# Values of four key tiles and their sums in one group on every fourth step of an attention stage

## The chip, the cores and the metric

The kernel runs on one Trainium2 chip, on 8 cores, as the same program with other data on each. A core has TensorE (PE, matrix products; its weight loads are shown apart as PEld), VectorE (DVE), ScalarE (ACT), GpSimd (POOL) and SyncE (SP, which issues DMAs). The engines run side by side and wait for each other by semaphores. The metric is device time in microseconds (us) of the slowest core.

## What is computed

Attention with rotary position codes over 4 sequences of 4096 tokens (width 1024, 16 heads of 64), with a LayerNorm before and a residual after, and then three blocks of two quantized linear layers with low-rank additions:

```python
q = (x @ Wq.T + bq).reshape(b, l, H, HD).transpose(0, 2, 1, 3)   # k, v likewise
q = _apply_rope(q, cos, sin); k = _apply_rope(k, cos, sin)
scores = jnp.einsum('bhsd,bhed->bhse', q, k) * scale
attn = jax.nn.softmax(scores, axis=-1)
out = jnp.einsum('bhse,bhed->bhsd', attn, v)
...
x = x + _L0_attn_ref(_layernorm(x, axis=-1), ...)
x = x + _L0_ffn_ref(_layernorm(x, axis=-1), ...)
```

## The kernel before

Each core takes one sequence's half: 2048 queries against 4096 keys. Three stages follow one another: a first stage normalizes and projects the first pair of heads, the second (`p2_*`, 160 to 1333 us of the profile) is attention, the third is the output projection and the linear layers. Only the second is touched.

The second stage makes 1024 **steps** j: 8 pairs of heads x 4 blocks of 512 queries x 32 key tiles of 128. In the text kt is j modulo 32, the key tile in its block. A step has three parts:

- **scores** (`scores`, L665 and L668, 512 columns each): two matmuls that work side by side, one for each head, into one half of `ps_s`. `ps_s` has two halves, so scores(j) can start once the exponential of step j-2 is done (semaphore `exp_done`).
- **exp** (`p2_act`, L778): ScalarE reads that half of `ps_s` and writes the 128x1024 probabilities to `pp`, a ring of six (`NPB` = 6). On even steps j it also waits (`pd_done`) until the sums of steps j-6 and j-5 have been formed, so that their place in the ring is free.
- **values** (`pv`, L681 and L683): two matmuls side by side that add probabilities times values into `ps_o`; and, once for two steps, the **sums** (L691), four matmuls side by side that add up the rows of `pp` into `ps_d`, the softmax's denominator.

TensorE takes its instructions strictly in the written order: in each step first scores(j+2), then on odd steps the values of j-1 and j and their sums (the first pair of a block one step later, at kt 2), and then what `plan_pair` lays on the step: the projections of the next pair of heads, the **bursts** (L233 for keys and queries, 8 matmuls of 512 columns; L226 for values, 16 of 256 columns), each over five steps s0 to s0+4 with s0 = 0, 6, 12, 18, 24 of a block, and between them at s0+5 (kt 5, 11, 17, 23, 29) a **single**: the selection of the denominators (`select`), a small low-rank product for a weight (`lora`, L710), or a norm for the next pair's bound. Bursts are cut 3, 0, 3, 0, 2 over the five steps (6, 0, 6, 0, 4 for values). Pairs 0 to 5 have 20 bursts or slots of them each, pair 6 has 12, and pair 7 has none, only singles. VectorE evicts each burst's or single's bank of `ps_x` (two banks; semaphore `aux_free`), normalizes the output block at kt 0 to 9 and applies the rotary codes. Before the last five steps of each pair but the last ScalarE also computes the next pair's bias (`bound_bias`).

Of the kernel before, what the change touches and what calls it, by code (L numbers as in the profile page):

```python
# [23 lines left out]
NPB = 6  # L24
# [53 lines left out]
def last_v_use(g):  # L78

    if g == 0:  # L80
        return NFIRST - 8
    return max(u for (_, _, k, a, u) in PLAN[2 * g - 1] if k == "V") + 1
# [9 lines left out]
def build_nc():  # L92
# [23 lines left out]
    with es:  # L116
        def sem(name):
            return es.enter_context(nc.semaphore(name))
# [4 lines left out]
        def sb(stack, name, shape, dt):  # L123
            return stack.enter_context(nc.sbuf_tensor(name, shape, dt))
# [30 lines left out]
        pd_done = sem("pd_done")  # L155
        o_ev = sem("o_ev")
        d_ev = sem("d_ev")
# [18 lines left out]
        ones32 = mats[:, 288:320]  # L176
# [22 lines left out]
        with e_att:  # L199
# [17 lines left out]
            def xbank(u):  # L217
                return ps_x[:, (u % 2) * 512:(u % 2) * 512 + 512]
# [114 lines left out]
            def bound_b(t, u):  # L333
                t.matmul(ps_x[:, (u % 2) * 512:(u % 2) * 512 + 1], onef[0:1, :],
                         mrow[0:1, 6:7], start=True, stop=True).then_inc(aux_full, 1)
# [286 lines left out]
            with e2:  # L622
                pp = sb(e2, "pp", [128, NPB * 1024], BF16)
# [13 lines left out]
                ps_d = e2.enter_context(nc.psum_tensor("ps_d", [128, 512], F32))  # L637
# [14 lines left out]
                def p2_pe(t):  # L652
                    def scores(j):
                        p, qk = j // 128, j % 128
                        qblk, kt = qk // 32, qk % 32
                        if qk == 0 and p > 0:
                            t.wait_ge(rope_done, 6 * (p + 1))
                        if qk == 24 and p == 0:
                            t.wait_ge(rope_done, 6)
                        if j >= 2:  # L660
                            t.wait_ge(exp_done, j - 1)
                        k0 = (p % 2) * T + kt * 128
                        q0 = (p % 2) * OT + qblk * 512
                        o0 = (j % 2) * 1024
                        t.matmul(ps_s[:, o0:o0 + 512], kb[0:64, k0:k0 + 128],  # L665
                                 qb_[0:64, q0:q0 + 512], start=True, stop=True,
                                 tile_position=(0, 0))
                        t.matmul(ps_s[:, o0 + 512:o0 + 1024], kb[64:128, k0:k0 + 128],  # L668
                                 qb_[64:128, q0:q0 + 512], start=True, stop=True,
                                 tile_position=(64, 0)).then_inc(s_done, 1)  # L670

                    def pv(j):
                        p, kt = j // 128, j % 32
                        if kt == 0 and j > 0:
                            t.wait_ge(o_ev, j // 32)
                        if j % 256 == 0 and j > 0:
                            t.wait_ge(aux_free, last_v_use(p // 2))
                        t.wait_ge(exp_done, j + 1)
                        v0 = ((p // 2) % 2) * 8192 + kt * 256 + (p % 2) * 128
                        b0 = (j % NPB) * 1024  # L680
                        t.matmul(ps_o[0:64, :], vb[:, v0:v0 + 64], pp[:, b0:b0 + 512],  # L681
                                 start=(kt == 0), stop=(kt == 31), tile_position=(0, 0))
                        t.matmul(ps_o[64:128, :], vb[:, v0 + 64:v0 + 128],  # L683
                                 pp[:, b0 + 512:b0 + 1024],
                                 start=(kt == 0), stop=(kt == 31), tile_position=(0, 64))
                        if kt % 2 == 1:
                            if kt == 1 and j > 1:
                                t.wait_ge(d_ev, j // 32)
                            a0 = ((j - 1) % NPB) * 1024
                            for i, c0 in enumerate((a0, a0 + 512, b0, b0 + 512)):  # L690
                                ins = t.matmul(ps_d[32 * i:32 * i + 32, :], ones32,  # L691
                                               pp[:, c0:c0 + 512], start=(kt == 1),
                                               stop=(kt == 31), tile_position=(0, 32 * i))
                            ins.then_inc(pd_done, 1)

                    def select(u):
                        t.wait_ge(d_ev, select.n + 1)
                        select.n += 1
                        t.wait_ge(aux_free, u - 1)
                        t.matmul(xbank(u), selm, denb[:], start=True, stop=True  # L700
                                 ).then_inc(aux_full, 1)
                    select.n = 0

                    def lora(u, unit):
                        ci, half = unit // 2, unit % 2
                        i, c = ci // 8, ci % 8
                        r = 32 * (i % 4)
                        t.wait_ge(lab_ld, 32 if i < 4 else 64)
                        t.wait_ge(aux_free, u - 1)
                        t.matmul(xbank(u), lab[r:r + 32, c * 128:(c + 1) * 128],  # L710
                                 lab[r:r + 32, 1024 + half * 512:1536 + half * 512],
                                 start=True, stop=True, tile_position=(r, 0)
                                 ).then_inc(aux_full, 1)

                    scores(0)
                    scores(1)
                    for p in range(NPAIR):
                        for n in range(128):
                            j, kt = p * 128 + n, n % 32
                            if j + 2 < NS:  # L720
                                scores(j + 2)


                            if kt == 2:
                                pv(j - 2)
                                pv(j - 1)
                            elif kt % 2 == 1 and kt > 1:
                                pv(j - 1)
                                pv(j)
                            row = use_at(p, n)  # L730
                            if row is None:
                                continue
                            s0, ns, kind, arg, u = row
                            if n > s0 and kind not in ("K", "Q", "V"):
                                continue
                            if kind == "SEL":
                                select(u)
                            elif kind == "L":
                                lora(u, arg)
                            elif kind in ("NK0", "NK1", "NQ"):  # L740
                                t.wait_ge(sqq_done, 6 * p + 1 +
                                          {"NK0": 2, "NK1": 4, "NQ": 6}[kind])
                                t.wait_ge(aux_free, u - 1)
                                norm_mm(t, u)
                            elif kind == "BT":
                                t.wait_ge(mx_done, p + 2)
                                t.wait_ge(aux_free, u - 1)
                                bound_t(t, u)
                            elif kind == "BB":
                                t.wait_ge(pm_done, p + 2)  # L750
                                t.wait_ge(aux_free, u - 1)
                                bound_b(t, u)
                            else:

                                cuts = (0, 3, 3, 6, 6, 8)
                                m0, m1 = cuts[n - s0], cuts[n - s0 + 1]
                                if kind == "V":
                                    m0, m1 = 2 * m0, 2 * m1
                                w = p // 2 + 1 if kind == "V" else p + 1
                                if n == s0:  # L760
                                    t.wait_ge(aux_free, u - 1)
                                    if kind == "V":
                                        t.wait_ge(wv_ld[w % 2], 16 * (w // 2 + 1))
                                    else:
                                        t.wait_ge(wqk_ld[w % 2], 16 * (w // 2 + 1))
                                for m in range(m0, m1):
                                    proj_mm(t, w, kind, arg, m, u, xbank(u))
                    select(NUSE)
# [740 lines left out]
```

## Time and profile before

| | us |
|---|---|
| median of 3 runs (lowest, highest) | 1920.11 (1918.3, 1920.79) |
| the profiled execution, device time | 1918.74 |
| its span on core 4, the slowest (fastest core: 1907.2) | 1916.9 |
| PE busy, share of the span | 1695.1, 88% |
| ACT busy | 1448.1, 76% |
| DVE busy | 887.9, 46% |
| second stage, first to last exp start | 160.6 to 1331.1 |
| ACT idle ahead of the exps, and of it for scores | 78.0, 55.1 |
| PE idle ahead of the scores, for exps | 49.9 |

Matmuls are pipelined, so a busy PE is not at its peak; the distance from one matmul's start to the next one's says more, and two that work side by side start within 0.01 us. "Idle before" is the time an engine stood still ahead of a row, with what released it.

### The profile page before, as it was taken

What the parts mean: (1) busy time and instruction counts of PE and PEld (TensorE: products, weight loads), DVE (VectorE), ACT (ScalarE), POOL (GpSimd) and SP (SyncE); (2) the same over time, 40 slices, a digit from 0 to 9 for tenths busy, and PEclk for the clock granted to TensorE, in tenths of its full rate; (3) what the DMA queues carried; (4) which work ended last, traced back from release to release, by engine and by line L of the source; (5) the groups of instructions that cost most, each with busy time, mean ns of one, the idle gap of its engine ahead of it and who ended that gap; (6) DMA issues with size and microseconds to landing.
All of it is one profiled execution on the core that took longest, in us unless ns stands there. A gap on an engine that the chain in (4) does not pass through costs nothing. (4 is left out here: it accounts for less than half of the span.)

```text
span 1916.9 us, 32822 instructions; the slowest of 8 cores (1907.2 to 1916.9 us)
## 1 busy us (share of the span) xinstructions
PE 1695.1 (88%) x10850; PEld 622.7 (32%) x10850; DVE 887.9 (46%) x1398; ACT 1448.1 (76%) x1514; POOL 152.5 (8%) x166
## 2 busy tenths in 40 slices
PE   2668999999999999999999998886388999999799
PEld 1443233233233233233233222221133334434333
DVE  3654654643543654653553653533265332332633
ACT  4556999999999999999999999997044854764560
POOL 0010000000000000000000000000242000001600
PEclk9888999999999999999999999999689999999999
DMA  8434212213222322221321221331973011011312
GB/s 252 138 83 83 70 34 66 71 37 76 67 50 54 72 57 51 67 64 35 77 64 26 76 54 49 86 78 47 252 226 126 1 45 44 1 45 67 132 56 121
DMA packets 70334, 148.41 MB, mean 77 GB/s; under 512 B 8864, under 2 KB 29728, under 8 KB 69152
## 3 DMA queue, kind: packets, MB, share of 16 engines
q1 hardware_dynamic: 52640, 111.96, 18.4%
q0 software_dynamic: 17536, 34.36, 9.6%
q8 instruction: 97, 1.59, 0.3%
q14 instruction: 61, 0.50, 0.1%
HBM read 121.91 MB, written 33.55 MB: 81 GB/s over the span
## 5 line engine op out<-in xcount | busy, mean ns | idle before, releaser
L778 ACT ACTIVATE pp<-ps_s,biasM 128x1024 bf16<-128x1024 f32 x1024 | 1089.3, 1114 | 78.0 <-PE ps_s L668 55.1
L665 PE MATMUL ps_s<-qb,kb 64*128 64x512 bf16 x1024 | 393.2, 386 | 55.3 <-ACT pp L778 49.9
L668 PE MATMUL ps_s<-qb,kb 64*128 64x512 bf16 x1024 | 396.0, 388 | 0.0
L681 PE MATMUL ps_o<-pp,vb 128*64 128x512 bf16 x1024 | 318.1, 392 | 0.3 <-DVE oraw L800 0.2
L683 PE MATMUL ps_o<-pp,vb 128*64 128x512 bf16 x1024 | 318.2, 392 | 0.0
L665 PEld LDWEIGHTS ps_s<-qb,kb 64*128 64x128 bf16 x1024 | 94.5, 92 | 344.3 <-issue 343.3
L691 PE MATMUL ps_d<-pp,mats 128*32 128x512 bf16 x2048 | 205.1, 391 | 0.0
L233 PE MATMUL ps_x<-XT,wqk 128*128 128x512 bf16 x712 | 202.8, 390 | 0.8 <-issue 0.7
L1249 PE MATMUL ps_m<-wl,yb 128*128 128x512 bf16 x768 | 182.1, 380 | 0.0
L1220 PE MATMUL ps_m<-hT,wl 128*128 128x512 bf16 x768 | 181.8, 380 | 0.0
L252 DVE TENSOR_SCALAR raw<-ps_x,cols 128x512 bf16<-128x512 f32 x89 | 66.8, 750 | 187.5 <-PE ps_x L233 187.5
L967 POOL DMA_DIRECT2D qc<-qwT_in x96 | 50.7, 528 | 1099.6 <-DVE tS L824 1099.6
L806 DVE RECIPROCAL rec<-ps_x 128x128 f32<-128x128 f32 x128 | 108.6, 911 | 40.9 <-PE ps_x L700 40.3
L226 PE MATMUL ps_x<-wvb,XT 128*128 128x256 bf16 x896 | 124.2, 274 | 0.0
L244 DVE CAST vb<-ps_x 128x512 bf16<-128x512 f32 x56 | 38.7, 691 | 182.7 <-PE ps_x L226 182.3
L1373 DVE TENSOR_TENSOR ysq<-yb 128x512 bf16<-128x512 bf16 x96 | 55.9, 585 | 141.3 <-ACT yb L1306 140.1
L691 PEld LDWEIGHTS ps_d<-pp,mats 128*32 128x32 bf16 x2048 | 52.6, 93 | 211.0 <-issue 211.0
L1306 ACT ACTIVATE yb<-ps_m,cols 128x512 bf16<-128x512 f32 x96 | 64.7, 680 | 59.1 <-PE ps_m L1220 59.1
L681 PEld LDWEIGHTS ps_o<-pp,vb 128*64 128x64 bf16 x1024 | 70.9, 108 | 117.9 <-issue 117.9
L1094 ACT ACTIVATE hT<-ps_u 128x1024 bf16<-128x1024 bf16 x48 | 48.8, 1017 | 75.2 <-PE ps_u L1079 75.1
L1220 PEld LDWEIGHTS ps_m<-hT,wl 128*128 128x128 bf16 x768 | 74.4, 98 | 83.4 <-issue 1.9
L1249 PEld LDWEIGHTS ps_m<-wl,yb 128*128 128x128 bf16 x768 | 68.3, 98 | 83.9 <-issue 15.9
(123 smaller groups left out, 1726.1 us busy)
## 6 DMA issues: line engine op xcount, KB each, us to landing
sc<-sT_in SPq DMA_DIRECT2D x96, 256.0 KB
xt<-x_in SPq DMA_DIRECT2D x32, 512.0 KB, 5.5
swb<-raw SPq DMA_DIRECT2D x192, 64.0 KB, 2.0
qc<-qwT_in POOLq DMA_DIRECT2D x96, 128.0 KB, 4.0
w_bf<-wout SPq DMA_DIRECT2D x48, 256.0 KB, 3.5
wl<-w_bf POOLq DMA_DIRECT2D x6, 2048.0 KB, 8.6
yb<-x_in SPq DMA_DIRECT2D x16, 512.0 KB, 5.5
x2scr<-yb SPq DMA_DIRECT2D x16, 512.0 KB, 3.5
```

Source lines behind the costliest of these rows:

```text
L226: last = t.matmul(bank[:, j * 256:j * 256 + 256], XT[:, c * T + tok:c * T + tok + 128], wvb[:, (p % 2) * 2048 + c * 256:(p % 2) * 2048 + c ...
L233: last = t.matmul(bank, wqk[:, w0:w0 + 128], XT[:, m * T + arg * 512:m * T + arg * 512 + 512], start=(m == 0), stop=(m == 7))
L252: v.tensor_scalar(out=raw[:, c0:c0 + 512], in0=bank, scalar1=(col_bq(p) if kind == "Q" else col_bk(p)), scalar2=None, op0=ALU.add).then_in ...
L665: t.matmul(ps_s[:, o0:o0 + 512], kb[0:64, k0:k0 + 128], qb_[0:64, q0:q0 + 512], start=True, stop=True, tile_position=(0, 0))
L668: t.matmul(ps_s[:, o0 + 512:o0 + 1024], kb[64:128, k0:k0 + 128], qb_[64:128, q0:q0 + 512], start=True, stop=True, tile_position=(64, 0)).t ...
L681: t.matmul(ps_o[0:64, :], vb[:, v0:v0 + 64], pp[:, b0:b0 + 512], start=(kt == 0), stop=(kt == 31), tile_position=(0, 0))
L683: t.matmul(ps_o[64:128, :], vb[:, v0 + 64:v0 + 128], pp[:, b0 + 512:b0 + 1024], start=(kt == 0), stop=(kt == 31), tile_position=(0, 64))
L691: ins = t.matmul(ps_d[32 * i:32 * i + 32, :], ones32, pp[:, c0:c0 + 512], start=(kt == 1), stop=(kt == 31), tile_position=(0, 32 * i))
L778: s.activation(pp[:, (j % NPB) * 1024:(j % NPB) * 1024 + 1024], ps_s[:, (j % 2) * 1024:(j % 2) * 1024 + 1024], AF.Exp, bias=biasM[:, p % 2 ...
L806: ins = v.reciprocal(rec[:, i * 128:(i + 1) * 128], xbank(u)[:, i * 128:(i + 1) * 128])
L1220: ins = t.matmul(ps_m[:, (k % 4) * 512:(k % 4) * 512 + 512], wl[:, c * 1024 + o * 128:c * 1024 + (o + 1) * 128], hT[:, c * 2048 + tb * 512 ...
L1249: t.matmul(ps_m[:, m0:m0 + 512], yb[:, c * 2048 + g * 128: c * 2048 + (g + 1) * 128], wl[:, 8192 + c * 1024 + half * 512: 8192 + c * 1024 ...
```

## The change

On steps with kt modulo 4 equal to 3 TensorE now takes the values of four steps, j-3 to j, and then their two groups of sums, after scores(j+2). The sums' matmuls move from `pv` into a function of their own (`sums`). On the other three steps of four no values are taken. The bursts go to the steps of s0 to s0+4 that are not such group steps (there are always four): two matmuls on each (four for values). The singles stay on their steps, of which kt 11 and kt 23 are group steps; there the single comes after the group. ScalarE's, VectorE's, SyncE's and GpSimd's own orders stay as they are.

```diff
-                        if kt % 2 == 1:
-                            if kt == 1 and j > 1:
-                                t.wait_ge(d_ev, j // 32)
-                            a0 = ((j - 1) % NPB) * 1024
-                            for i, c0 in enumerate((a0, a0 + 512, b0, b0 + 512)):
-                                ins = t.matmul(ps_d[32 * i:32 * i + 32, :], ones32,
...
+                    def sums(j):
+
+                        kt = j % 32
+                        if kt == 1 and j > 1:
+                            t.wait_ge(d_ev, j // 32)
+                        a0, b0 = ((j - 1) % NPB) * 1024, (j % NPB) * 1024
+                        for i, c0 in enumerate((a0, a0 + 512, b0, b0 + 512)):
+                            ins = t.matmul(ps_d[32 * i:32 * i + 32, :], ones32,
+                                           pp[:, c0:c0 + 512], start=(kt == 1),
+                                           stop=(kt == 31), tile_position=(0, 32 * i))
+                        ins.then_inc(pd_done, 1)
...
-                            if kt == 2:
-                                pv(j - 2)
-                                pv(j - 1)
-                            elif kt % 2 == 1 and kt > 1:
-                                pv(j - 1)
-                                pv(j)
+                            if kt % 4 == 3:
+                                for i in range(j - 3, j + 1):
+                                    pv(i)
+                                sums(j - 2)
+                                sums(j)
...
-                                cuts = (0, 3, 3, 6, 6, 8)
-                                m0, m1 = cuts[n - s0], cuts[n - s0 + 1]
+                                free = [i for i in range(s0, s0 + 5) if i % 4 != 3]
+                                if n not in free:
+                                    continue
+                                m0 = 2 * free.index(n)
+                                m1 = m0 + 2
```

On TensorE, steps kt 6 and 7 of a block. Before: a burst's three matmuls, scores, the values of two steps (L681 and L683 twice), their sums, the next scores and burst.

```order
L233 MATMUL ps_x<-XT,wqk 128x512 [waits aux_free,wqk_ld_0]
L233 MATMUL ps_x<-XT,wqk 128x512 x2
L665 MATMUL ps_s<-qb,kb 128x512 [waits exp_done]
L668 MATMUL ps_s<-qb,kb 128x512
L681 MATMUL ps_o<-pp,vb 64x512 [waits exp_done]
L683 MATMUL ps_o<-pp,vb 64x512
L681 MATMUL ps_o<-pp,vb 64x512 [waits exp_done]
L683 MATMUL ps_o<-pp,vb 64x512
L691 MATMUL ps_d<-pp,mats 32x512 x4
L665 MATMUL ps_s<-qb,kb 128x512 [waits exp_done]
```

The same engine and step 7 in the changed kernel (L694 is the sums' new line):

```order
L665 MATMUL ps_s<-qb,kb 128x512 [waits exp_done]
L668 MATMUL ps_s<-qb,kb 128x512
L681 MATMUL ps_o<-pp,vb 64x512 [waits exp_done]
L683 MATMUL ps_o<-pp,vb 64x512
L681 MATMUL ps_o<-pp,vb 64x512 [waits exp_done]
L683 MATMUL ps_o<-pp,vb 64x512
L681 MATMUL ps_o<-pp,vb 64x512 [waits exp_done]
L683 MATMUL ps_o<-pp,vb 64x512
L681 MATMUL ps_o<-pp,vb 64x512 [waits exp_done]
L683 MATMUL ps_o<-pp,vb 64x512
L694 MATMUL ps_d<-pp,mats 32x512 x8
L665 MATMUL ps_s<-qb,kb 128x512 [waits exp_done]
```

Between the two scores there now stand eight value matmuls and eight of the sums, where there were four and four.

On TensorE, the first steps of a block (kt 1 to 3). Before: two scores in a row, then the block's first two values and sums, which wait for the eviction of the last block (`o_ev`, `d_ev`), and a burst behind them.

```order
L665 MATMUL ps_s<-qb,kb 128x512 [waits exp_done]
L668 MATMUL ps_s<-qb,kb 128x512
L665 MATMUL ps_s<-qb,kb 128x512 [waits exp_done]
L668 MATMUL ps_s<-qb,kb 128x512
L681 MATMUL ps_o<-pp,vb 64x512 [waits o_ev,exp_done]
L683 MATMUL ps_o<-pp,vb 64x512
L681 MATMUL ps_o<-pp,vb 64x512 [waits exp_done]
L683 MATMUL ps_o<-pp,vb 64x512
L691 MATMUL ps_d<-pp,mats 32x512 [waits d_ev]
L691 MATMUL ps_d<-pp,mats 32x512 x3
L233 MATMUL ps_x<-XT,wqk 128x512 x3
L665 MATMUL ps_s<-qb,kb 128x512 [waits exp_done]
```

The changed kernel, kt 0 to 3 of the same block:

```order
L233 MATMUL ps_x<-XT,wqk 128x512 [waits aux_free,wqk_ld_0]
L233 MATMUL ps_x<-XT,wqk 128x512
L665 MATMUL ps_s<-qb,kb 128x512 [waits exp_done]
L668 MATMUL ps_s<-qb,kb 128x512
L233 MATMUL ps_x<-XT,wqk 128x512 x2
L665 MATMUL ps_s<-qb,kb 128x512 [waits exp_done]
L668 MATMUL ps_s<-qb,kb 128x512
L233 MATMUL ps_x<-XT,wqk 128x512 x2
L665 MATMUL ps_s<-qb,kb 128x512 [waits exp_done]
L668 MATMUL ps_s<-qb,kb 128x512
L681 MATMUL ps_o<-pp,vb 64x512 [waits o_ev,exp_done]
```

The burst's matmuls moved, two by two, behind each scores of the free steps, and the block's first values moved from kt 2 to kt 3.

## Rows read from the trace of the kernel before

**Rows 1.** Busy time of each engine in pair 1, with granted clock (PEclk).

```profile
310.00:459.00 149.00, 146.16 (x1029) 47.35 (x1027) 75.85 (x112) 137.64 (x133) 6.33 (x12) 1.00 0.24 57
```

**Rows 2.** ACT's exp line: shortest, median, longest ns, first and last start.

```profile
L778 ACT ACTIVATE pp<-ps_s,biasM x1024: 1105/1113/1142, 160.6 to 1331.1; 128x1024 bf16<-128x1024 f32 x171
```

**Rows 3.** Timeline of ACT: start, duration (us), instruction, count, [idle before].

```profile
241.42 3.32 ACT L778 ACTIVATE pp<-ps_s,biasM 128x1024 bf16<-128x1024 f32 x3 [0.59 <-PE ps_s L668]
...
278.57 3.32 ACT L778 ACTIVATE pp<-ps_s,biasM 128x1024 bf16<-128x1024 f32 x3 [0.60 <-PE ps_s L668]
...
310.30 5.13 ACT L778 ACTIVATE pp<-ps_s,biasM 128x1024 bf16<-128x1024 f32 x5 [0.21 <-PE ps_s L668]
...
1191.34 0.19 ACT L346 ACTIVATE pmb<-pmb 128x1 f32<-128x1 f32 x1
...
1192.22 3.12 ACT L778 ACTIVATE pp<-ps_s,biasM 128x1024 bf16<-128x1024 f32 x3 [0.15 <-issue]
1196.28 16.55 ACT L778 ACTIVATE pp<-ps_s,biasM 128x1024 bf16<-128x1024 f32 x16 [0.93 <-PE ps_s L668]
...
1252.93 6.13 ACT L778 ACTIVATE pp<-ps_s,biasM 128x1024 bf16<-128x1024 f32 x6 [0.15 <-PE ps_s L668]
```

**Rows 4.** Timeline of PE in pair 1, the second matmul of each couple left out.

```profile
323.68 0.39 PE L665 MATMUL ps_s<-qb,kb 64*128 64x512 bf16 x1
...
324.00 0.61 PE L233 MATMUL ps_x<-XT,wqk 128*128 128x512 bf16 x2
324.54 0.39 PE L665 MATMUL ps_s<-qb,kb 64*128 64x512 bf16 x1
...
324.86 0.40 PE L681 MATMUL ps_o<-pp,vb 128*64 128x512 bf16 x1
...
325.10 0.38 PE L681 MATMUL ps_o<-pp,vb 128*64 128x512 bf16 x1
...
325.41 0.40 PE L691 MATMUL ps_d<-pp,mats 128*32 128x512 bf16 x4
325.74 0.39 PE L710 MATMUL ps_x<-lab 32*128 32x512 bf16 x1
```

**Rows 5.** Timeline of PE where a norm (L297, shaped as the sums) follows sums.

```profile
710.40 0.40 PE L691 MATMUL ps_d<-pp,mats 128*32 128x512 bf16 x4
710.62 0.39 PE L297 MATMUL ps_x<-sqb,mats 128*32 128x512 bf16 x4
710.95 0.39 PE L665 MATMUL ps_s<-qb,kb 64*128 64x512 bf16 x1
```

**Rows 6.** Timeline of PE and ACT at kt 2 of a block.

```profile
462.11 0.37 PE L665 MATMUL ps_s<-qb,kb 64*128 64x512 bf16 x1 [0.54 <-ACT pp L778]
...
464.09 0.39 PE L665 MATMUL ps_s<-qb,kb 64*128 64x512 bf16 x1
...
464.58 1.11 ACT L778 ACTIVATE pp<-ps_s,biasM 128x1024 bf16<-128x1024 f32 x1 [0.60 <-PE ps_s L668]
```

**Rows 7.** The page's group of the values' weight loads: busy us, mean ns.

```profile
L681 PEld LDWEIGHTS ps_o<-pp,vb 128*64 128x64 bf16 x1024 | 70.9, 108 | 117.9 <-issue 117.9
```

**Rows 8.** Timeline of PE at the end of pair 6, behind a bias of ScalarE.

```profile
1193.48 0.58 PE L665 MATMUL ps_s<-qb,kb 64*128 64x512 bf16 x1 [1.51 <-ACT pp L778]
...
1194.02 0.63 PE L681 MATMUL ps_o<-pp,vb 128*64 128x512 bf16 x1
...
1194.45 0.63 PE L681 MATMUL ps_o<-pp,vb 128*64 128x512 bf16 x1
...
1195.02 0.62 PE L691 MATMUL ps_d<-pp,mats 128*32 128x512 bf16 x4
1195.57 0.60 PE L665 MATMUL ps_s<-qb,kb 64*128 64x512 bf16 x1
```

**Rows 9.** Busy time of each engine there, with PEclk: core 4, then core 0.

```profile
1193.60:1196.80 3.20, 3.20 (x16) 0.62 (x16) 0.30 (x1) 2.27 (x3) 0.53 (x1) 0.50 0.46 164
...
1186.00:1198.00 12.00, 8.89 (x64) 2.57 (x63) 4.36 (x7) 11.41 (x15) 0.53 (x1) 1.00 0.34 83
```

More of the change, by code:

```diff
@@ L685, in pv @@
                                  start=(kt == 0), stop=(kt == 31), tile_position=(0, 64))
-                        if kt % 2 == 1:
-                            if kt == 1 and j > 1:
-                                t.wait_ge(d_ev, j // 32)
-                            a0 = ((j - 1) % NPB) * 1024
-                            for i, c0 in enumerate((a0, a0 + 512, b0, b0 + 512)):
-                                ins = t.matmul(ps_d[32 * i:32 * i + 32, :], ones32,
-                                               pp[:, c0:c0 + 512], start=(kt == 1),
-                                               stop=(kt == 31), tile_position=(0, 32 * i))
-                            ins.then_inc(pd_done, 1)
+                    def sums(j):
[8 more added lines that the diff above has]
+                        ins.then_inc(pd_done, 1)
                     def select(u):
```

## The prediction

> **What bounds the kernel now.** I read the page first, then the busy time by pair, then ACT's timeline for its gaps, and last PE's timeline matmul by matmul. In pair 1 PE is busy 146 of 149 us at a granted clock of 1.00 [rows 1]. ACT is not full: in pair 7, where no bursts stand, six exps take 6.13 us, so with a duration of 1.11 [rows 2] their pitch is (6.13 - 1.11) / 5 = 1.00 us [rows 3]. In pairs 0 to 5 a block of 32 steps takes 278.57 - 241.42 = 37.15 us, 1.16 a step, and the reader sees the gaps "<-PE ps_s" in ACT's rows [rows 3]. So pairs 0 to 5 and much of pair 6 go at PE's pace, and pair 7 nearly at ACT's.
>
> PE's pace is made of distances from start to start. A change of the kind of matmul costs about 0.1: sums to a norm of the same shape is 0.22, while scores to values is 0.32, values to sums 0.31, sums to a single 0.33, norm to scores 0.33 [rows 4, 5]. Values to values is 0.24. A scores with a burst of two behind it is 0.86 to the next scores [rows 4].
>
> **What the change saves on PE.** In a block, before and in pairs 0 to 5: 37.15. After, by PE's work alone: the group step is scores to values 0.32, three more values 3 x 0.24 = 0.72, values to sums 0.31, sums to sums 0.22 (taken from the norm behind sums), sums to scores 0.33: 1.90 between two scores [rows 4, 5]. A block has 8 of these, 15.2; 20 free steps with a burst at 0.86, 17.2; three free steps with a single, about 0.64 each, 1.9; one free step with nothing, 0.2; and two singles behind groups, 0.32 each. That is 35.1, or 2.0 less a block. The Trainium skill ("TensorEngine Tiling", Key Properties) says that changing the tiling mode drains TensorE, and the trace agrees that a change costs 0.1 us; if that rule were the whole matter, the time would be that of the first rival below.
>
> **What it adds: the group stands between two scores, and ACT waits for the second.** Let exp(4g+3) end at time 0. PE then starts scores(4g+5), whose half of ps_s has just come free, 0.15 later (the exp that started at 1192.22 ended at 1193.33, PE's row is at 1193.48) [rows 3, 8]. The group of 1.90 follows, and only behind it scores(4g+6). The exp starts 0.49 after its scores (464.09 to 464.58) [rows 6]. So exp(4g+6) starts at 0.15 + 1.90 + 0.49 = 2.54. ACT has two exps to make meanwhile, and is ready at 2 x 1.00 - 0.11 = 1.89: it stands still for 0.65 more than its pitch, which the trace will show as a gap of 0.54. Then exp(4g+6) and (4g+7) take 1.00 + 1.11 to the latter's end, which is the next time 0. A period of four steps is 0.15 + 1.90 + 0.49 + 2.11 = **4.65**, in every pair, with or without bursts: PE's own work of at most 1.90 + 3 x 0.86 = 4.48 hides in it, since the three free scores are ready before ACT asks for them. The kernel shows this mechanism today at one place: at kt 2 scores that wait for ACT are followed by values, sums and a burst, 1.98 to the next scores, and ACT stands still for 0.60 [rows 6], in each block [rows 3].
>
> What stands on this path: 8 periods of 4.65 are 37.2 a block; the two singles behind groups add 0.32 each (two of eight in a pair are norms, 0.22); the bias ahead of exp(123) of a pair, 1192.22 - 1191.34 = 0.88 [rows 3], falls on the second exp of a period, so all of it counts, seven times. A pair is 4 x 37.2 + 8 x 0.3 + 0.9 = 152.1.
>
> Before and after: pair 0 took 310.30 - 160.57 = 149.7 (its start included) [rows 2, 3], now about 152.5, +2.8. From 310.30, step 128, to 1196.28, step 894, are 766 steps in 886.0 [rows 3], now 766 / 128 x 152.1 = 910.2, +24.2. The last 129 steps, to 1331.1, took 134.8 [rows 2, 3], now 129 / 128 x 151.3 = 152.5, +17.7; the tail has one more group of sums, +0.2. Sum +45, with a steady clock.
>
> **The clock.** At the end of pair 6 PE waits 1.51 us for ACT, and its next matmuls run at half pace: values to values 0.43 in place of 0.24 [rows 8], granted clock 0.50, that is 1.2 GHz and not 2.4; core 0 kept 1.00 in the same stretch [rows 9]. After the change and without bursts (about 52 steps of pair 6, 128 of pair 7: 45 periods) PE issues in a period the group, two scores at once, and in the remaining 2.5 us one scores more, waiting about 1.3 and then 0.8 us. That is as thin as what stood ahead of the fall. A period at the lower clock is: scores to values 0.54, 3 x 0.43, values to sums 0.57, sums to sums 0.43 as the values, sums to scores 0.55, together 3.38; scores to exp 1195.57 to 1196.28, 0.71; so 0.15 + 3.38 + 0.71 + 2.11 = 6.35 [rows 3, 8], 1.7 more than 4.65. Ends: no period falls, 0; all 45 do, +76. Since the lower clock makes PE denser, and the clock rose again behind the dense matmuls of [rows 8] (from 1198 on pair 7's exps of [rows 3] go at their pitch), I take a third, 15 periods, +26. In pairs 0 to 5 bursts fill the free steps and I take none.
>
> Bounds of what the trace doesn't show, on +45 + 26: four values in a row could start every 0.22, as matmuls without a change do: 3 x 0.02 x 256 = -15. If the third and fourth weight load (0.11) [rows 7] were not hidden, 0.22 + 0.11 = 0.33: 2 x 0.09 x 256 = +46. I take the 0.24 of the second values, whose load is hidden. The Trainium skill ("TensorE: Matmul & The Clock Gate", Part 3, what overlaps and what doesn't) says that a weight load overlaps running matmuls only when the row group differs; the four values share their rows, so that by this rule the group would be longer, but already the second value's 0.24 is less than 0.33.
>
> Costs at nothing: the eviction of a burst has one free step and a single to be ready in (at least 0.96 from scores to scores to burst); if VectorE is late by a rotary step, up to 1 us a pair, +7. The waits for o_ev and d_ev move a step later, with more room. pp's ring: exp(4g+6) needs the first sums of the group, which stand ahead of its scores anyway. SP's and POOL's queues go by VectorE's steps and are not moved.
>
> **Forecast.** 1918.74 + 45 + 26 = 1990 for the profiled execution; the median of before is 1.4 above its profiled run, so 1991.
>
> **Rivals.**
> - *PE's work decides, the path through ACT doesn't:* 24 blocks x -2.0 = -48, 1872. For it: PE is busy 146 of 149 and the change takes switches away. Against: ACT has only two halves of ps_s ahead. It holds if the group is at most 1.89 - 0.15 - 0.49 = 1.25 between two scores; six couples of 0.22 alone are 1.32.
> - *The clock holds:* +45, 1965. For: core 0 held it. *It stays low through all unburst steps:* +45 + 76, 2041.
> - *Weight loads don't hide:* 46 more, 2011 to 2037.
> - *No change:* the gains of pairs 0 to 5 cancel pair 7's loss; needs a period of about 4.47, a group of 1.72, values every 0.18.
>
> **How the numbers follow.** Forecast (1975 to 2008) 0.58; clock holds 0.23; loads not hidden 0.06; low throughout 0.06; PE decides 0.05; no change 0.02. The range leaves out the last three, and part of the loads': 1956 to 2012. Faster by over 0.2% (what a measurement here can tell from no change) 0.05, within 0.02, slower 0.93.
>
> **What would show it.** Right: ACT's timeline has a gap of about 0.5 "<-PE ps_s" every fourth exp in all pairs, 0.3 longer at kt 14 and 26; scores to scores across a group 1.9; a period 4.65 in pair 1, where PE now waits for ACT at the group's scores; pairs 6 and 7 with granted clock under 1. Wrong: exps of pairs 0 to 5 at a pitch under 1.15, values in a row at other than 0.24, or pair 7 at 4.65 and clock 1.00 throughout (then 1965).

## The result, and the profile after

| | before | after |
|---|---|---|
| median of 4 runs, us (lowest, highest) | 1920.45 (1918.3, 2028.13) | 2001.11 (1997.93, 2095.6) |
| ratio after / before, 95% interval | | 1.0418 [1.0395, 1.0442] |
| profiled execution, device time | 1918.74 | 2000.84 |
| span on core 4 (fastest core) | 1916.9 (1907.2) | 1999.1 (1986.5) |
| second stage on core 4, first to last exp start | 1170.5 | 1253.6 |

The change makes the kernel slower by 4.2%; the time lies in the forecast range, 10 us above the forecast of 1991. The highest run of each kernel was disturbed, and the ratios here and below leave such runs out. The second stage grew by 83.1 us and the span of the same core by 82.2: all of the loss is where the change is. By pair on core 4, from the start of one pair's first exp to that of the next (the last to the last exp start):

| pair | 0 | 1 | 2 | 3 | 4 | 5 | 6 | 7 |
|---|---|---|---|---|---|---|---|---|
| before | 149.7 | 148.5 | 148.6 | 148.6 | 148.8 | 148.5 | 145.1 | 132.7 |
| after | 153.3 | 150.7 | 150.9 | 150.7 | 154.0 | 150.7 | 164.3 | 178.9 |

Pairs 0 to 5 lose 17.6 together, pair 6 loses 19.2, pair 7 46.2. Two groups of the page's list of the costliest instructions of the changed kernel (count, busy us, mean ns; then the idle time just before them and its releaser) say between whom:

```profile
L782 ACT ACTIVATE pp<-ps_s,biasM 128x1024 bf16<-128x1024 f32 x1024 | 1058.9, 1115 | 191.4 <-PE ps_s L668 190.3
L665 PE MATMUL ps_s<-qb,kb 64*128 64x512 bf16 x1024 | 394.9, 394 | 120.7 <-ACT pp L782 106.5
```

An exp still takes 1.115 us. What grew is ScalarE's idle time for scores, from 55.1 to 190.3, and with it TensorE's idle time for exps, from 49.9 to 106.5. Each now waits for the other, at different places of the period, and neither is full. The busy time of each engine in pairs 1, 6 and 7 (window, length, then PE, PEld, DVE, ACT, POOL, each with its count, and the granted clock) tells where the two parts of the loss lie:

```profile
310.00:460.00 150.00, 140.72 (x1012) 47.33 (x1022) 75.17 (x112) 132.08 (x132) 6.36 (x12) 1.00 0.23 56
1071.00:1222.00 151.00, 128.23 (x830) 36.44 (x843) 72.25 (x108) 123.75 (x120) 5.30 (x10) 0.89 0.20 51
1222.00:1410.00 188.00, 136.43 (x822) 35.24 (x820) 55.48 (x77) 136.90 (x135) 9.54 (x18) 0.77 0.22 55
```

In pair 1 the clock is 1.00 as in [rows 1], and PE, busy 146.16 of 149 before, is down to 140.72 of 150: it is busy for less time and still the pair is longer. In pairs 6 and 7 the granted clock is 0.89 and 0.77, a mean of stretches at 2.4 and at 1.2 GHz.

ScalarE's timeline in pair 1 (start, duration, instruction, count, idle before), to be read against [rows 3]:

```profile
332.37 4.13 ACT L782 ACTIVATE pp<-ps_s,biasM 128x1024 bf16<-128x1024 f32 x4 [0.48 <-PE ps_s L668]
336.98 4.13 ACT L782 ACTIVATE pp<-ps_s,biasM 128x1024 bf16<-128x1024 f32 x4 [0.48 <-PE ps_s L668]
341.90 4.13 ACT L782 ACTIVATE pp<-ps_s,biasM 128x1024 bf16<-128x1024 f32 x4 [0.80 <-PE ps_s L668]
```

Four exps at their own pitch, then a stop of 0.48, or of 0.80 where a single stands behind the group. The period is 336.98 - 332.37 = 4.61. TensorE's timeline of one such group, the second matmul of each couple left out, against [rows 4]:

```profile
334.63 0.37 PE L665 MATMUL ps_s<-qb,kb 64*128 64x512 bf16 x1
...
334.95 0.40 PE L681 MATMUL ps_o<-pp,vb 128*64 128x512 bf16 x1
...
335.19 0.38 PE L681 MATMUL ps_o<-pp,vb 128*64 128x512 bf16 x1
...
335.41 0.38 PE L681 MATMUL ps_o<-pp,vb 128*64 128x512 bf16 x1
...
335.62 0.38 PE L681 MATMUL ps_o<-pp,vb 128*64 128x512 bf16 x1
...
335.94 0.61 PE L694 MATMUL ps_d<-pp,mats 128*32 128x512 bf16 x8
336.48 0.39 PE L665 MATMUL ps_s<-qb,kb 64*128 64x512 bf16 x1
```

From scores to scores 336.48 - 334.63 = 1.85: 0.32, then values every 0.24, 0.22 and 0.21, 0.32 to the sums, and 0.54 over the two groups of sums to the next scores. The exp that this last scores feeds starts at 336.98, 0.50 behind it, and the row above shows it as the one ScalarE waited for.

In pair 7 the same timeline of ScalarE reads:

```profile
1264.18 4.13 ACT L782 ACTIVATE pp<-ps_s,biasM 128x1024 bf16<-128x1024 f32 x4 [0.48 <-PE ps_s L668]
1270.63 4.13 ACT L782 ACTIVATE pp<-ps_s,biasM 128x1024 bf16<-128x1024 f32 x4 [2.31 <-PE ps_s L668]
1276.75 4.13 ACT L782 ACTIVATE pp<-ps_s,biasM 128x1024 bf16<-128x1024 f32 x4 [1.99 <-PE ps_s L668]
1282.23 4.13 ACT L782 ACTIVATE pp<-ps_s,biasM 128x1024 bf16<-128x1024 f32 x4 [1.35 <-PE ps_s L668]
```

The gaps are 0.48, or 1.35 to 2.31. Ahead of each of the longer ones TensorE went at half pace in all or part of the group, as its timeline shows ahead of the exp at 1282.23:

```profile
1278.01 0.37 PE L665 MATMUL ps_s<-qb,kb 64*128 64x512 bf16 x1 [0.78 <-ACT pp L782]
...
1279.01 0.37 PE L665 MATMUL ps_s<-qb,kb 64*128 64x512 bf16 x1 [0.61 <-ACT pp L782]
...
1279.79 0.39 PE L681 MATMUL ps_o<-pp,vb 128*64 128x512 bf16 x1
...
1280.01 0.60 PE L681 MATMUL ps_o<-pp,vb 128*64 128x512 bf16 x1
...
1280.54 1.04 PE L694 MATMUL ps_d<-pp,mats 128*32 128x512 bf16 x8
...
1281.52 0.60 PE L665 MATMUL ps_s<-qb,kb 64*128 64x512 bf16 x1
```

PE waits 0.78 and 0.61 us for exps, starts the group at full pace (values 0.22 apart), and from 1280.01 on goes at half of it: the sums take 0.98 to the next scores in place of 0.54, and the group 2.51 in place of 1.85.

### The profile page after: what moved, and what is told of

Read it like the earlier page. It is cut to its first block and busy times, and to the rows that moved or that the text cites. A ratio compares the mean times of both kernels' runs of the same rounds, so it can differ in the third digit from the quotient of the medians.

```text
span 1999.1 us, 32686 instructions; the slowest of 8 cores (1986.5 to 1999.1 us)
## 1 busy us (share of the span) xinstructions
PE 1692.8 (85%) x10714; PEld 626.0 (31%) x10850; DVE 887.2 (44%) x1398; ACT 1417.6 (71%) x1514; POOL 152.3 (8%) x166
## 3 DMA queue, kind: packets, MB, share of 16 engines
q8 instruction: 97, 1.59, 0.3%
## 5 line engine op out<-in xcount | busy, mean ns | idle before, releaser
L782 ACT ACTIVATE pp<-ps_s,biasM 128x1024 bf16<-128x1024 f32 x1024 | 1058.9, 1115 | 191.4 <-PE ps_s L668 190.3
L665 PE MATMUL ps_s<-qb,kb 64*128 64x512 bf16 x1024 | 394.9, 394 | 120.7 <-ACT pp L782 106.5
L681 PE MATMUL ps_o<-pp,vb 128*64 128x512 bf16 x1024 | 292.1, 411 | 0.9 <-ACT pp L782 0.9
L683 PE MATMUL ps_o<-pp,vb 128*64 128x512 bf16 x1024 | 292.3, 411 | 0.0
L694 PE MATMUL ps_d<-pp,mats 128*32 128x512 bf16 x2048 | 169.0, 409 | 0.0
L252 DVE TENSOR_SCALAR raw<-ps_x,cols 128x512 bf16<-128x512 f32 x89 | 66.8, 750 | 183.1 <-PE ps_x L233 183.1
L681 PEld LDWEIGHTS ps_o<-pp,vb 128*64 128x64 bf16 x1024 | 96.1, 113 | 120.5 <-issue 74.6
L226 PE MATMUL ps_x<-wvb,XT 128*128 128x256 bf16 x896 | 132.5, 275 | 0.0
L683 PEld LDWEIGHTS ps_o<-pp,vb 128*64 128x64 bf16 x1024 | 96.7, 113 | 0.0
```

The lines of the kernel that those rows point to most:

```text
L226: last = t.matmul(bank[:, j * 256:j * 256 + 256], XT[:, c * T + tok:c * T + tok + 128], wvb[:, (p % 2) * 2048 + c * 256:(p % 2) * 2048 + c ...
L665: t.matmul(ps_s[:, o0:o0 + 512], kb[0:64, k0:k0 + 128], qb_[0:64, q0:q0 + 512], start=True, stop=True, tile_position=(0, 0))
L683: t.matmul(ps_o[64:128, :], vb[:, v0 + 64:v0 + 128], pp[:, b0 + 512:b0 + 1024], start=(kt == 0), stop=(kt == 31), tile_position=(0, 64))
L694: ins = t.matmul(ps_d[32 * i:32 * i + 32, :], ones32, pp[:, c0:c0 + 512], start=(kt == 1), stop=(kt == 31), tile_position=(0, 32 * i))
L782: s.activation(pp[:, (j % NPB) * 1024:(j % NPB) * 1024 + 1024], ps_s[:, (j % 2) * 1024:(j % 2) * 1024 + 1024], AF.Exp, bias=biasM[:, p % 2 ...
```

## The experiments

The theory: ScalarE has two scores ahead of it, and the group is longer than that cover; where TensorE has little to do its clock falls besides. Rivals: the ring of six places holds up the exps; the new cut of the bursts costs the time; TensorE's own work decides.

**The sums moved behind the next scores.** The values of four steps stay together, the sums follow scores of the step after. So that the ring doesn't hold the exps up instead, it has seven places, and the exps' wait goes to odd steps.

```diff
-NPB = 6
+NPB = 7
+                            if kt % 4 == 0 and j > 0:
+                                sums(j - 3)
+                                sums(j - 1)
                             if kt % 4 == 3:
                                 for i in range(j - 3, j + 1):
                                     pv(i)
-                                sums(j - 2)
-                                sums(j)
+                                if j == NS - 1:
+                                    sums(j - 2)
+                                    sums(j)
...
-                        if j >= NPB and j % 2 == 0:
+                        if j >= NPB and j % 2 == 1:
```

> The changed kernel with the two groups of sums taken out of the group and put behind the next scores, on the step after it; pp has seven places in place of six, so that no exp has to wait for the sums' new place (exp waits on odd steps). TensorE's work is the same, only its place differs. Theory (the group stands between two scores, on ScalarE's path): from scores to scores over the group 1.35 in place of 1.85 us, the period of four steps falls from 4.61 to what TensorE's work takes, about 4.5; pairs 1 to 5 at 147 us in place of 150.7, pair 7 at 132, clock steady: about 1908 us in all. Rival (it is the amount of TensorE's work, or the long run of values itself, that costs): no change, 2001. Rival (only the clock falls cost): pairs 1 to 5 stay at 150.7.

Measured: median of 10 runs 1909.56 (1903.02 to 1929.97), ratio to before 0.9934 [0.9902, 0.9966]. With every matmul of the change kept and the sums in another place (and one more place in the ring, which the next experiment tries alone), the loss of 80 us is a gain of 0.7%. ScalarE's and TensorE's timelines in pair 1 (core 0), in order of time:

```profile
336.87 4.17 ACT L786 ACTIVATE pp<-ps_s,biasM 128x1024 bf16<-128x1024 f32 x4 [0.29 <-PE ps_s L668]
...
338.13 0.37 PE L665 MATMUL ps_s<-qb,kb 64*128 64x512 bf16 x1
...
339.44 0.39 PE L665 MATMUL ps_s<-qb,kb 64*128 64x512 bf16 x1
...
339.76 0.62 PE L694 MATMUL ps_d<-pp,mats 128*32 128x512 bf16 x8
340.30 0.60 PE L233 MATMUL ps_x<-XT,wqk 128*128 128x512 bf16 x2
340.84 0.39 PE L665 MATMUL ps_s<-qb,kb 64*128 64x512 bf16 x1
...
341.33 4.17 ACT L786 ACTIVATE pp<-ps_s,biasM 128x1024 bf16<-128x1024 f32 x4 [0.29 <-PE ps_s L668]
...
342.59 0.37 PE L665 MATMUL ps_s<-qb,kb 64*128 64x512 bf16 x1 [0.72 <-ACT pp L786]
```

The stretch of 1.85 between two scores has become two: 1.31 over the values (339.44 - 338.13), and 1.40 over the sums and a burst (340.84 - 339.44). Pairs 1 to 5 take 146.0 to 148.2 on core 0, and pair 7 takes 131.8, a shade less than before. There ScalarE stands still only for 0.25 after twelve or twenty exps, and the clock holds:

```profile
1278.36 20.39 ACT L786 ACTIVATE pp<-ps_s,biasM 128x1024 bf16<-128x1024 f32 x20 [0.25 <-PE ps_s L668]
1299.00 12.26 ACT L786 ACTIVATE pp<-ps_s,biasM 128x1024 bf16<-128x1024 f32 x12 [0.25 <-PE ps_s L668]
```

**The ring alone.** Seven places and the wait on odd steps, in the changed kernel and nothing else.

```diff
-NPB = 6
+NPB = 7
...
-                        if j >= NPB and j % 2 == 0:
+                        if j >= NPB and j % 2 == 1:
```

> The changed kernel with only the ring of seven places and the exp's wait on odd steps. Theory: exp(4g+6) waits for its scores, not for a place in the ring, so nothing changes: 2001, within 5 us. Rival (the ring of six and its sums hold ScalarE): faster by up to 0.48 us a period, 256 x 0.48 = 120 us.

Measured: lowest of 4 runs 1997.1, the profiled one 2000.84 (1997.93 and 2000.84 in the changed kernel). The pairs of core 0 are the changed kernel's (150.8 to 151.0 in pairs 1 to 3 and 5, 177.2 in pair 7), and so is the gap:

```profile
336.24 4.13 ACT L782 ACTIVATE pp<-ps_s,biasM 128x1024 bf16<-128x1024 f32 x4 [0.48 <-PE ps_s L668]
```

So the ring of six is not what holds the changed kernel, and what the first experiment won came from moving the sums.

**A group made longer.** In the changed kernel a third group of sums is added between the other two: the second two steps' four matmuls are done twice, so these steps count twice in the denominator.

```diff
                                 sums(j - 2)
+                                a0, b0 = ((j - 1) % NPB) * 1024, (j % NPB) * 1024
+                                for i, c0 in enumerate((a0, a0 + 512, b0, b0 + 512)):
+                                    t.matmul(ps_d[32 * i:32 * i + 32, :], ones32,
+                                             pp[:, c0:c0 + 512], start=False,
+                                             stop=False, tile_position=(0, 32 * i))
                                 sums(j)
```

> The changed kernel with one group of sums more in each group of four steps: the second pair's four matmuls stand twice, so every second pair counts twice in the softmax's denominator. Theory (the whole length of the group is on ScalarE's path): +0.21 us in each of 256 periods, 4.61 to 4.82, pairs 1 to 5 at 157.5 us in place of 150.7; about +54 us, 2054, less what a denser TensorE gains at the clock of pairs 6 and 7. Rival (TensorE's amount of work decides; it has about 0.15 us a period to spare in pairs 1 to 5): +0.06 a period, pairs 1 to 5 at 152.6, about 2015.

Measured: 2055.87 (2048.43 to 2077.86), ratio to before 1.0689 [1.0659, 1.0719]. ScalarE's timeline in pair 1 (core 0):

```profile
341.12 4.13 ACT L787 ACTIVATE pp<-ps_s,biasM 128x1024 bf16<-128x1024 f32 x4 [0.69 <-PE ps_s L668]
345.94 4.13 ACT L787 ACTIVATE pp<-ps_s,biasM 128x1024 bf16<-128x1024 f32 x4 [0.69 <-PE ps_s L668]
```

And TensorE's there:

```profile
343.38 0.37 PE L665 MATMUL ps_s<-qb,kb 64*128 64x512 bf16 x1
...
344.69 0.40 PE L694 MATMUL ps_d<-pp,mats 128*32 128x512 bf16 x4
344.92 0.39 PE L732 MATMUL ps_d<-pp,mats 128*32 128x512 bf16 x4
...
345.45 0.39 PE L665 MATMUL ps_s<-qb,kb 64*128 64x512 bf16 x1
```

The group is 345.45 - 343.38 = 2.07, 0.22 longer, and the gap and the period grow by 0.21, to 0.69 and 4.82. The added matmuls cost their whole length, 32 times a pair (157.7 against 150.7), although PE is not full: the group lies on the path.

**TensorE kept busy in pairs 6 and 7.** In the changed kernel each free step of these pairs that has neither burst nor single gets two matmuls of 512 columns that nobody reads, into the bank of the next use.

```diff
+                    def fill(p, n):
+                        later = [r[4] for r in PLAN[p] if r[0] > n]
+                        later += [r[4] for r in PLAN[p + 1]] if p < 7 else [NUSE]
+                        u = min(later)
+                        t.wait_ge(aux_free, u - 1)
+                        for m in range(2):
+                            t.matmul(xbank(u), wqk[:, m * 128:m * 128 + 128],
+                                     XT[:, m * T:m * T + 512], start=True, stop=True)
...
+                            if row is None and p >= 6 and kt % 4 != 3:
+                                fill(p, n)
```

> The changed kernel with two matmuls that are not needed (results never read) on each free step of pairs 6 and 7 that has neither burst nor single, so that TensorE is as dense there as in pairs 1 to 5. Theory (clock falls where TensorE is thin): granted clock 1.00 in pairs 6 and 7, both at about 151 us in place of 164 and 179: about 1961 us. Rival (pairs 6 and 7 are slow for another reason, such as the singles or the waits themselves): no gain, or slower by the added matmuls, 2001 or more.

Measured: 1964.1 (1961.59 to 1966.36), ratio to before 1.021 [1.017, 1.025]. More work on TensorE gives 37 us back. Its windows over pairs 6 and 7 on core 4, columns as above:

```profile
1069.00:1221.00 152.00, 143.73 (x956) 41.22 (x956) 76.33 (x113) 131.06 (x131) 6.34 (x12) 0.99 0.21 55
1222.00:1365.00 143.00, 135.91 (x907) 38.75 (x907) 50.59 (x70) 126.30 (x123) 8.97 (x17) 1.00 0.27 69
```

The granted clock is 0.99 and 1.00, pair 6 takes 153.7 and pair 7 149.0, and ScalarE's gap there is the 0.48 of pair 1:

```profile
1304.92 4.13 ACT L793 ACTIVATE pp<-ps_s,biasM 128x1024 bf16<-128x1024 f32 x4 [0.48 <-PE ps_s L668]
1309.53 4.13 ACT L793 ACTIVATE pp<-ps_s,biasM 128x1024 bf16<-128x1024 f32 x4 [0.48 <-PE ps_s L668]
```

So the loss splits on core 4: 1212.7 - 1170.5 = 42 us with the clock held (but for one fall in pair 6, which the changed kernel has too), and 1253.6 - 1212.7 = 41 by the fallen clock (10.6 in pair 6, 29.9 in pair 7). By the same difference of the second stages the clock's part is 32 to 43 on the eight cores.

**The bursts' cut alone.** The kernel before, with values and sums where they were, and bursts of two.

```diff
-                                cuts = (0, 3, 3, 6, 6, 8)
-                                m0, m1 = cuts[n - s0], cuts[n - s0 + 1]
+                                free = [i for i in range(s0, s0 + 5) if i % 4 != 3]
+                                if n not in free:
+                                    continue
+                                m0 = 2 * free.index(n)
+                                m1 = m0 + 2
```

> The kernel before with only the bursts' new cut: two matmuls on each step of a burst that is not a group step; values and sums as before. Theory: the bursts' place adds one change of kind in some steps but no group; pairs 1 to 5 within 1 us of 148.6, about 1923 us. Rival (the new cut itself is what slows the changed kernel): most of the 80 us, 1970 or more.

Measured: ratio 1.004 [1.0011, 1.0068], lowest run 1924.68. Pairs 1 to 3 and 5 take 149.3 to 149.4 on core 0, 0.8 more than before, and the second stage of core 4 is 7 us longer: the cut by itself costs some 5 to 8 us and isn't the main loss.

**The sums by fours, the values by twos.** Built on the theory: TensorE still changes to the sums only every fourth step, but the group between two scores is short. The bursts have their old cut; the ring stays at six.

```diff
+                            if kt % 2 == 1:
+                                pv(j - 1)
+                                pv(j)
                             if kt % 4 == 3:
-                                for i in range(j - 3, j + 1):
-                                    pv(i)
                                 sums(j - 2)
                                 sums(j)
...
-                                free = [i for i in range(s0, s0 + 5) if i % 4 != 3]
-                                if n not in free:
-                                    continue
-                                m0 = 2 * free.index(n)
-                                m1 = m0 + 2
+                                cuts = (0, 3, 3, 6, 6, 8)
+                                m0, m1 = cuts[n - s0], cuts[n - s0 + 1]
```

> Values in pairs on every odd step as before (at kt 1 too), the sums of four steps together on every fourth step, bursts cut as before (3, 0, 3, 0, 2). Between two scores stand at most scores to values 0.32, 0.24, values to sums 0.31, 0.22, sums to scores 0.31: 1.40 us, so exp(4g+6) is held 0.15 + 1.40 + 0.49 - 1.89 = 0.15 at most, and TensorE saves one change of kind in four steps. Theory (what counts is the stretch between two scores, and TensorE's work where that fits): pairs 1 to 5 at about 144 us in place of 148.6, pair 7 at 135 in place of 132.7, about 1894 us in all, faster than both. Rival (fewer groups and changes on TensorE don't pay): 1920.

Measured: 1896.97 (1893.13 to 1901.09), ratio to before 0.9882 [0.9861, 0.9903]. This beats both kernels. TensorE's timeline in pair 1 (core 4):

```profile
342.38 0.37 PE L665 MATMUL ps_s<-qb,kb 64*128 64x512 bf16 x1 [0.32 <-ACT pp L780]
...
343.25 0.62 PE L694 MATMUL ps_d<-pp,mats 128*32 128x512 bf16 x8
343.80 0.39 PE L665 MATMUL ps_s<-qb,kb 64*128 64x512 bf16 x1
```

The group is 1.42, and ScalarE goes on through eight exps where the changed kernel stops after four:

```profile
335.67 4.20 ACT L780 ACTIVATE pp<-ps_s,biasM 128x1024 bf16<-128x1024 f32 x4 [0.37 <-PE ps_s L668]
340.11 8.38 ACT L780 ACTIVATE pp<-ps_s,biasM 128x1024 bf16<-128x1024 f32 x8 [0.25 <-PE ps_s L668]
```

Pairs 1 to 3 and 5 take 143.5 to 143.8, 5 us less than before; pair 4 takes 145.1. In pair 7, without bursts, this kernel is slower than before: 136.0 in place of 132.7. ScalarE's timeline there:

```profile
1231.97 20.84 ACT L780 ACTIVATE pp<-ps_s,biasM 128x1024 bf16<-128x1024 f32 x20 [0.37 <-PE ps_s L668]
1253.17 12.48 ACT L780 ACTIVATE pp<-ps_s,biasM 128x1024 bf16<-128x1024 f32 x12 [0.37 <-PE ps_s L668]
```

Twenty exps, one single of 0.32 among them, take 1253.17 - 1231.97 = 21.20, so a period of four is (21.20 - 0.32) / 5 = 4.18.

**The first experiment with another cut.** Its bursts were cut so that the step with the group of sums carries little.

```diff
-                                free = [i for i in range(s0, s0 + 5) if i % 4 != 3]
-                                if n not in free:
-                                    continue
-                                m0 = 2 * free.index(n)
-                                m1 = m0 + 2
+                                cuts = ((0, 1, 4, 7, 7, 8) if s0 % 4 == 0 else
+                                        (0, 3, 3, 3, 6, 8))
+                                m0, m1 = cuts[n - s0], cuts[n - s0 + 1]
```

> The kernel of the first experiment (values of four steps in a group, sums behind the next scores, ring of seven), with the bursts cut so that the step with the sums carries at most one or two of their matmuls: 1, 3, 3, 0, 1 from kt 0, 12 and 24, and 3, 0, 0, 3, 2 from kt 6 and 18. Theory: no stretch between two scores is over 1.4 us, and the step with the sums loses one change of kind: pairs 1 to 5 at about 144 us, pair 7 at 132, about 1889 us. Rival (the cut of the bursts doesn't matter): as the first experiment, 1908.

Measured: 1901.47 (1897.09 to 1908.79), ratio 0.9902 [0.9867, 0.9938]. Pairs 1 to 3 and 5 take 143.9 to 144.1, but pairs 0 and 4 take 149.2 and 147.5, and the whole misses its 1889 by 12. The trace of core 0 shows bursts that wait 2.29 us for an eviction in pairs 0, 4 and 6, and a granted clock of 0.50 at two of these places (from 206.8 and 787.0 on); that these make up the 12 was not tested.

## Why the prediction came out as it did

**The group on ScalarE's path: right, shown.** The prediction's path was 0.15 from an exp's end to the scores, the group, 0.49 to the exp and 2.11 for two exps. With the group as measured in each kernel:

| kernel | group, scores to scores | path: 0.15 + group + 0.49 + 2.11 | period, pair 1 (no single in it) | period, pair 7 (clock held) |
|---|---|---|---|---|
| changed | 1.85 | 4.60 | 4.61 | 4.61 |
| third group of sums | 2.07 | 4.82 | 4.82 | 4.83 |
| sums by fours, values by twos | 1.42 | 4.17 | 4.45 to 4.57 with bursts | 4.18 |
| sums behind the next scores | 1.31 | 4.06 | 4.46 | 4.06 |

In pair 7, where no bursts stand, all four kernels lie on the path to 0.01 (the last: 1299.00 - 1278.36 = 20.64 for twenty exps with one single, and (20.64 - 0.32) / 5 = 4.06). In pair 1 the first two do, and the gap of 0.48 stands beside the forecast of 0.54. The sums by fours lie above their path in pair 1, because with bursts TensorE's own distances are longer: its scores at 335.17 and 339.62 are 4.45 apart with no wait between them. The sums behind the next scores lie above it too, but there a longer path through ScalarE decides, over two stretches: an exp of 1.11, its end to the scores 0.15 (336.87 + 1.11 = 337.98, and 338.13), 1.31, 1.40, and 0.49 to the exp at 341.33, together 4.46. In all periods of pair 1 on core 0 these scores start 0.14 or 0.15 behind that exp's end, also where TensorE has waited 0.72 for it (342.59). At kt 14 and 26 the gap is 0.80, 0.32 longer, as forecast. A pair of 150.7 stands beside 152.1: 32 x 4.61 + 8 x 0.3 + 0.9 = 150.8.

**The size of the group: 1.90 forecast, 1.85 measured.** The first values behind values start after 0.24, but the next after 0.22 and 0.21: the bound that the prediction kept below its sum, in part. The bound above it, weight loads that don't hide, did not come: the group has the same loads as before, of 113 ns in the mean (108 in [rows 7]), and in pairs 0 to 5, apart from the one fall of the clock told of below, no value in a group starts more than 0.24 behind the one before. The Trainium skill ("TensorE: Matmul & The Clock Gate", Part 3, what overlaps and what doesn't) says that a weight load overlaps a running matmul only when their row groups differ; these values share their rows, and by the trace (0.22 and 0.21 from start to start, with loads of 0.11) their loads are hidden, so here the measurement decides.

**Without the clock's part: +45 forecast, +42 measured** (the changed kernel with TensorE kept busy in pairs 6 and 7). By place: pairs 0 to 5 17.2, pair 6 8.6, pair 7 16.3. The shorter group took 1.4 a pair off the forecast in pairs 1 to 3 and 5. Pairs 0, 4 and 6 gave part of that back: in the kept-busy kernel they stand some 2.5, 1.8 and 3.0 above pair 5 (the 1.2 of pair 0's start taken off), an estimate of 7 us for the late evictions told of below, which the sum held at nothing. So 45 and 42 lie this close in part by luck: without the late evictions it would be some 35.

**The clock: right in kind, too small.** The prediction let 15 of the 45 periods without bursts fall, at 1.7 us each, +26. Measured is +41 on core 4. From 1071 us on ScalarE's timeline has 32 stops for scores of 1.34 to 2.34 us, all others being 0.80 or less. Two of them stand behind a late eviction in pair 6, and the kept-busy kernel has these too; the other 30 lie in the periods without bursts. So the step that failed is the choice of "a third": 30 of the 45 fell, and not at the full 1.7 but at 41 / 30 = 1.4 in the mean, since in about half of them the clock falls only within the group, as at 1280.01. [rows 8] and [rows 9] held one fall only, and gave no ground for how often it would come. The other cores show the same in pair 7, which takes 171.5 to 181.7. This term alone, 15 us too small on this core, is more than the 10 us by which the forecast was low.

**"In pairs 0 to 5 I take none": missed once, small.** Pair 4 takes 154.0 on core 4, 3.3 more than pair 5. TensorE, VectorE and ScalarE in the second block of pair 4, in order of time:

```profile
809.98 0.69 DVE L291 TENSOR_TENSOR sqb<-kb 128x1024 bf16<-128x1024 bf16 x1
810.59 0.74 DVE L252 TENSOR_SCALAR raw<-ps_x,cols 128x512 bf16<-128x512 f32 x1
...
811.62 0.59 PE L233 MATMUL ps_x<-XT,wqk 128*128 128x512 bf16 x2 [1.59 <-DVE raw L252]
...
812.47 0.64 PE L681 MATMUL ps_o<-pp,vb 128*64 128x512 bf16 x1
...
812.90 0.63 PE L681 MATMUL ps_o<-pp,vb 128*64 128x512 bf16 x1
...
816.00 4.13 ACT L782 ACTIVATE pp<-ps_s,biasM 128x1024 bf16<-128x1024 f32 x4 [2.25 <-PE ps_s L668]
```

A burst waits 1.59 for an eviction (L252) that stands behind a rotary step and its squares (L291), the group behind it runs at half pace (values 0.43 apart), and ScalarE stops for 2.25. That is the late eviction that the prediction priced at up to 7 us and left out of its sum; such waits come three times, in pairs 0, 4 and 6 (1.54, 1.59 and 1.63, 4.8 us in all), and the clock that fell behind this one was not in the price; on cores 1, 5 and 6 it fell in pair 0 in place of pair 4. This is read from the traces and was not tried.

**The rivals.** "PE's work decides" would have been 1872: PE's work did fall (140.72 busy in pair 1, with more time to do it in), but it is not the bound while the group is long. The prediction's point from which ScalarE would not be held at all, a group of 1.25, fits pair 7: groups of 1.31 and 1.42 give periods of 4.06 and 4.18, over 4 x 1.00 by about as much as they are over 1.25. As a condition for being faster than before it was too strict: with bursts a group of 1.42 already leaves the period to PE's distances, and both kernels with short groups beat the one before. "The clock holds", 1965, is about what the kept-busy kernel gives, 1964.1; the two agree as closely as this only because the misses told of above cancel in part. "Loads not hidden" falls with the 0.22 and 0.21 from value to value, "no change" with the period of 4.61.

## What to carry to other kernels

Count, for the engine that must be fed, the longest stretch of other work that stands between two instructions that feed it, and hold that against the cover its buffers give (here two halves of `ps_s`, about 1.25 us between two scores); work saved elsewhere gives nothing back while that stretch decides. Look also at two long stretches in a row: where the sums stood behind the next scores, 1.31 and 1.40 one after the other made the period 4.46, and the longer of them alone would have made it 4.15 (0.15 + 1.40 + 0.49 + 2.11). In this kernel grouping like with like paid only while the group stayed short: the sums by fours with values by twos (and the bursts' old cut, worth some 5 to 8 us in the kernel before) gained 1.2%, while all four in one group lost 4.2%. Where TensorE is left with little to do and waiting, read its granted clock in each stretch before taking a duration measured in a dense one.

## What the runs showed of the hardware that was not expected

TensorE's granted clock fell in pair 7 behind waits of 0.78 and 0.61 us (in many of these periods 1.15 and 0.61), not only behind one long wait as the 1.51 of [rows 8], and it fell again and again, so that its mean was 0.77 over 188 us. In the kernel with the sums behind the next scores, TensorE had the same work in pair 7, its clock held, and the pair took 131.8 us; what in the spacing of the matmuls decides between the two was not settled. Couples of value matmuls in a row start every 0.21 to 0.22 us from the third on, with their weight loads hidden.
